# The skip term u x D as a seventeenth transposed sum, with the ends of the kernel arranged anew

**Profile.** One profiled execution on the slowest core, in us unless ns is written; L12 is line 12 of the kernel. 1 busy time (PEld: TensorE's weight loads), 2 busy tenths in 40 slices (PEclk: granted clock), 3 DMA queues, 4 the chain that ended last, 5 costly groups with the idle time before them and its releaser, 6 DMA issues.

```text
span 1085.4 us, 13767 instructions
## 1 busy us (share of the span) xinstructions
PE 954.6 (88%) x4312; PEld 603.0 (56%) x4312; DVE 908.1 (84%) x718; ACT 779.5 (72%) x1235; POOL 828.9 (76%) x430
## 2 busy tenths in 40 slices
PE   3598678787999999999999899999999888999987
PEld 2355365465665557555755466545755575646445
DVE  1568899998999989999999999998999999868500
ACT  4735776887788767878599768877798757776432
POOL 0665999888979797889988997879888997766200
PEclk9678879988999999999999999999999999999999
DMA  6445765474547456554657454745556364645100
GB/s 189 125 147 184 226 196 175 121 237 150 151 142 244 143 160 165 168 176 127 185 147 215 151 170 120 233 142 159 165 152 212 121 191 125 170 95 111 61 11 5
DMA packets 100839, 167.45 MB, mean 154 GB/s; under 512 B 12320, under 2 KB 36320, under 8 KB 100512
## 3 DMA queue, kind: packets, MB, share of 16 engines
q1 hardware_dynamic: 100768, 166.58, 51.8%
HBM read 159.19 MB, written 7.34 MB: 153 GB/s over the span
## 4 chain that ended last, share of the span: by engine, by line
PE 47%; ACT 18%; DVE 16%; issue 14%; POOL 3%; DMA 1%; SPq 0%; DVEq 0%; POOLq 0%; ACTq 0%
DVE bank_d L841 11%; PE bank_m L1029 10%; PE bank_m L959 8%; PE bank_y L1114 8%; PE bank_m L1035 6%; ACT L535 5%; ACT bank_d L650 5%; PE bank_m L1006 2%; POOL state L504 2%; PE bank_m L1014 2%; PE bank_m L1041 2%; DVE state L846 2%; DVE state L839 1%; PE bank_m L977 1%; PE bank_m L1020 1%
## 5 line engine op out<-in xcount | busy, mean ns | idle before, releaser
L504 POOL TENSOR_TENSOR state<-du,b_rows 128x1024 f32<-128x1024 f32 (+1 forms) x288 | 603.4, 2119 | 104.3 <-PE bank_y L1114 100.3
L841 DVE TENSOR_TENSOR_SCAN bank_d<-bank_d,state 128x1024 f32<-128x1024 f32 (+1 forms) x225 | 461.2, 2050 | 66.4 <-ACT bank_d L650 41.1
L650 ACT ACTIVATE bank_d<-delta,a_neg 128x512 f32<-128x512 f32 (+1 forms) x576 | 345.0, 634 | 108.9 <-DVE state L846 95.6
L1114 PEld LDWEIGHTS bank_y<-ident,state 128*128 128x128 f32 x2048 | 240.3, 146 | 82.1 <-issue 55.9
L1114 PE MATMUL bank_y<-ident,state 128*128 128x128 f32 x2048 | 262.2, 281 | 18.7 <-POOL state L509 10.4
L846 DVE TENSOR_TENSOR state<-bank_d,c_rows 128x1024 f32<-128x1024 f32 (+1 forms) x225 | 248.7, 1105 | 7.8
L509 POOL TENSOR_TENSOR state<-state,c_rows 128x1024 f32<-128x1024 f32 (+1 forms) x63 | 134.0, 2127 | 13.6 <-DVE state L839 13.3
L1035 PE MATMUL bank_m<-hidA,h_s 128*128 128x512 f32 (+1 forms) x288 | 124.6, 583 | 16.0 <-ACT relu_dt L631 8.9
L839 DVE TENSOR_TENSOR_SCAN state<-bank_d,state 128x1024 f32<-128x1024 f32 (+1 forms) x63 | 128.7, 2042 | 4.2 <-ACT bank_d L650 4.2
L959 PE MATMUL bank_m<-xnT,w_conv 128*128 128x508 f32 (+7 forms) x288 | 118.1, 560 | 6.5 <-DVE x1T L865 4.4
L1029 PE MATMUL bank_m<-hidB,h_s 128*128 128x512 f32 (+1 forms) x288 | 117.3, 561 | 2.3 <-DVE hidB L878 2.2
(11 more groups left out here) (114 smaller groups left out, 995.4 us busy)
## 6 DMA issues: line engine op xcount, KB each, us to landing
b_rows<-bc_store SPq DMA_DIRECT2D x224, 256.0 KB, 4.2
c_rows<-bc_store SPq DMA_DIRECT2D x224, 256.0 KB, 4.3
wsel<-merged SPq DMA_DIRECT2D x32, 512.0 KB, 3.5
b_rows<-bc_store SPq DMA_DIRECT2D x64, 128.0 KB, 4.1
c_rows<-bc_store SPq DMA_DIRECT2D x64, 128.0 KB, 4.2
merged<-hidA SPq DMA_DIRECT2D x8, 512.0 KB, 3.9
h_s<-in_h SPq DMA_DIRECT2D x2, 1024.0 KB, 7.6
xin<-in_x SPq DMA_DIRECT2D x7, 256.0 KB, 5.4
```

What stands on the lines that cost most here:

```text
L504: nc.gpsimd.tensor_tensor(split(unit_state(u)), du[:, d, :, :width(g)], per_half(b_rows, u), ALU.mult).then_inc(S.bx_ready, 1)
L650: ins = act.activation(split(unit_decay(u))[:, h], delta[:, d, h, :width(g)], ACT.Exp, scale=a_neg[:, h, n:n + 1])
L841: dve.tensor_tensor_scan(decay, decay, drive, 0.0, ALU.mult, ALU.add).then_inc(S.scanned, 1)
L1114: ins = pe.matmul(bank_y[:, h, s * P:(s + 1) * P], split(unit_state(u))[:, h, s * LEN:(s + 1) * LEN], ident[:, :], start=(n == 0 and s == ...
```

**Old kernel.**

| what | value |
|---|---|
| median of 3 runs | 1086.81 us (1085.54 to 1088.22) |
| the profiled execution: time, span | 1087.67 us, 1085.4 us |
| busy in the span: TensorE, VectorE, ScalarE, GpSimd | 954.6, 908.1, 779.5, 828.9 us |
| busy from 540 to 940 us, in the same order | 371.89, 376.92, 314.65, 344.50 us |
| TensorE busy from 1020 us to the end | 51.19 of 66 us |
| chain that ended last: TensorE, ScalarE, VectorE, issue, GpSimd | 47%, 18%, 16%, 14%, 3% |

**Reference program.**

```python
def step(h, inp):
    d, b, c, ut = inp
    dA = jnp.exp(d[:, :, None] * A)
    h = dA * h + (d * ut)[:, :, None] * b[:, None, :]
    y = jnp.einsum('bdn,bn->bd', h, c)
    return (h, y)
...
return ys.transpose(1, 0, 2) + u * D
...
y = y * jax.nn.silu(z)
return y @ out_proj_w.T
```

**Patch.** GpSimd writes u x D into `gated` (free at that time), half by half; TensorE sums its transposes with those of the last state, and `turn_y` no longer multiplies by the diagonal.

```diff
+            def skip(g, d):
+                wait_u(pool, g, d)
+                if g > 0:
+                    wait_filled(pool, g - 1, "out")
+                w = width(g)
+                for h in range(HALVES):
+                    ins = nc.gpsimd.tensor_scalar(gated[:, d, h, :w], (u_f, u_r)[d][:, g % 2, h, :w], c("skip_d", h), None, ALU.mult)
+                ins.then_inc(S.skipped, 1)
...
             def sum_states(u):
...
+                if n == NST - 1:
+                    pe.wait_ge(S.skipped, 2 * g + d + 1)
+                    for h in range(HALVES):
+                        for s in range(sequences(g)):
+                            pe.matmul(bank_y[:, h, s * P:(s + 1) * P], gated[:, d, h, s * LEN:(s + 1) * LEN], ident[:, :],
+                                      start=False, stop=False, is_transpose=True, skip_group_check=True)
...
             def turn_y(g, d):
                 pe.wait_ge(S.y_copied, 2 * g + d + 1)
-                wait(pe, S.skip_ready, 1)
-                w = width(g)
                 for h in range(HALVES):
-                    pe.matmul(bank_y[:, h, :w], skip[:, h], (u_f, u_r)[d][:, g % 2, h, :w], start=True, stop=False, skip_group_check=True)
```

```diff
+            sp.dma_start(col[:, :], columns).then_inc(S.small_loaded, 16)
             load_x(0)
-            for b in range(2):
-                rows = slice(64 * b, 64 * b + 64)
-                sp.dma_start(rot[rows, 0, :], delta_t[b:b + 1, :].to_broadcast([64, BATCH // 2])).then_inc(S.small_loaded, 16)
-                sp.dma_start(freq_amp[rows, 0:1], frequencies).then_inc(S.small_loaded, 16)
-                sp.dma_start(freq_amp[rows, 1:2], amplitudes).then_inc(S.small_loaded, 16)
-            sp.dma_start(col[:, :], columns).then_inc(S.small_loaded, 16)
...
             def rotation_tables():
-                act.wait_ge(S.small_loaded, 7 * 16)
+                use_table(EXP_LN)
+                act.wait_ge(S.small_loaded, 16)
...
+                use_table(SILU)
                 act.wait_ge(S.rot_dve, 4)
```

```diff
+        own = (xnT[:, 0:last_w], xnT[:, GT - last_w:], du[:, 0, 0, 0:last_w], du[:, 0, 1, 0:last_w],
+               relu_dt[:, :, :].rearrange(halves_of, c=2), log_dt[:, :, :].rearrange(halves_of, c=2))
+        shared = (gy[:, :], cT[:, :], glu_t[:, :], x1T[:, :], hidA[:, :, :], hidB[:, :, :])
...
             def take(g, name):
+                use_table(table_of(g, name))
                 wait_filled(act, g, name)
...
+    shifts = {0: FIRST_GROUP, NG - 2: NEXT_TO_LAST, NG - 1: LAST_GROUP}.get(g, {})
+    return at + shifts.get(name, 0.0)
```

More of the change, by code:

```diff
@@ L68 @@
        "w3": 74.5}
-GPS = {"power": -32.5, "residual": -13.0, "delta": (-4.0, 5.0), "inputs": (-3.5, 7.0)}
+GPS = {"power": -32.5, "residual": -11.5, "skip": (11.5, 23.5), "delta": (-4.0, 5.0), "inputs": (-3.5, 6.5)}
 BX_LEAD, WEIGH_LAG = 3, 1
@@ L76 @@
 TURN = (19.0, 36.0)
-LOADS = {"x": -38.5, "bc_store": (-7.5, 0.0), "selected": (24.0, 26.0, 28.0, 30.0), "store": 78.0}
+LOADS = {"x": -40.0, "bc_store": (-7.5, -1.0), "selected": (24.0, 26.5, 29.5, 30.0), "store": 78.0, "back": 3.0}
 ROW_LEAD, C_LEAD = 6, 3
-FIRST_GROUP = {"ur1": -3.0, "h1_1": 1.0, "h2_0": 3.5, "power": 1.5, "bc_store": 1.0, "ur0": 0.0, "z0": -8.5, "z1": -8.5,
[5 rows of a table removed]
-               "gate1": -2, "delta": -0.5, "inputs": -1, "normalise": -0.5, "gated": -1.5}
-LAST_GROUP = {"up0": 1.0, "uf1": -0.5, "h2_2": 4.5, "delta": -1, "ur0": -0.5, "h2_0": 8.5, "h2_1": 7.5, "h2_3": 0.5,
[3 rows of a table removed]
-              "bc_store": 0.5, "softplus": 1, "inputs": 0, "x1": -0.5, "normalise": -4}
+FIRST_GROUP = {"ur1": -2.5, "h1_1": 1.0, "h2_0": 3.5, "power": 3.5, "bc_store": 1.0, "ur0": -0.5, "z0": -8.0, "z1": -8.0,
[5 rows of a table added]
+               "gate1": -0.5, "delta": -0.5, "inputs": -1, "normalise": -1.0, "gated": -1.5, "back": 2, "sigmoid": -1.5}
+LAST_GROUP = {"up0": 5.0, "uf1": 4.5, "h2_2": 7.0, "delta": -1, "ur0": -0.5, "h2_0": 9.0, "h2_1": 9.5, "h2_3": 7.5,
[4 rows of a table added]
+              "scale": -0.5, "glu1": 0.5, "store": 4.5, "norm": -2, "back": 4}
+NEXT_TO_LAST = {"res": 0.0, "residual": -0.5, "copied": 0.0, "h2_1": 3.5, "glu0": 0.0, "hid1": 2, "ur1": -1, "store": -4,
[3 rows of a table added]
 FIRST, STEP, END = -48.0, 0.5, 96.0
 FILLS = tuple(FILL)
+DIRECT = {"gate": NG - 1, "h1_": NG - 1, "h2_": NG - 1}
 BY_VECTOR = ("glu0", "res", "up0", "up1", "up2", "up3", "w3")
@@ L104, in fill_plan, with direct @@
     return {(g, name): i for i, (_, g, _, name) in enumerate(sorted(order))}
+def direct(g, name):
+    return g >= DIRECT[name]
 def take_plan():
@@ L139, in wait, with build @@
         eng.wait_ge(signal, value)
-def build(nc, x, delta_t, expert_ids, amplitudes, frequencies, columns, conv_rows, w_in, w_x, w_dt, w_out, w_reduce, w_glu,
-          wi, wo, common_wi_a, common_wi_b, common_wo_a, common_wo_b,
-          experts_wi_a, experts_wi_b, experts_wo_a, experts_wo_b, w1, w2, h1, h2, w3, merged, bc_store, out):
+def build(nc, x, expert_ids, columns, conv_rows, w_in, w_x, w_dt, w_out, w_reduce, w_glu,
+          wi, wo, factors, w1, w2, h1, h2, w3, merged, bc_store, out):
     PI = float(np.pi)
@@ L219, in build @@
         base = hidB[:, 0:2, :]
+        halves_of = "p h (c t) -> p (h c) t"
+        last_w = width(NG - 1)
+        own = (xnT[:, 0:last_w], xnT[:, GT - last_w:], du[:, 0, 0, 0:last_w], du[:, 0, 1, 0:last_w],
+               relu_dt[:, :, :].rearrange(halves_of, c=2), log_dt[:, :, :].rearrange(halves_of, c=2))
+        shared = (gy[:, :], cT[:, :], glu_t[:, :], x1T[:, :], hidA[:, :, :], hidB[:, :, :])
         bank_d = [ctx.enter_context(nc.psum_tensor(f"bank_d{i}", [P, HALVES * GT], F32)) for i in range(2)]
@@ L268, in wait_hidden @@
         def wait_hidden(eng, g, name):
-            if g == NG - 1:
+            if direct(g, name):
                 wait_taken(eng, g, *all_of(name))
@@ L279, in c, with factor_room, factors_of, rooms @@
             return col[p, COLS[name] + k:COLS[name] + k + 1]
-        def factors(e):
-            room = wsel[0:2 * RANK, 2 * (e % 2):2 * (e % 2) + 2, :].rearrange("r a n -> r (a n)")
-            return room[:, 0:HID], room[:, HID:HID + FF], room[:, HID + FF:HID + 2 * FF], room[:, HID + 2 * FF:2 * HID + 2 * FF]
+        def factor_room(e):
+            return wsel[0:2 * RANK, 2 * (e % 2):2 * (e % 2) + 2, :].rearrange("r a n -> r (a n)")[:, 0:2 * (HID + FF)]
+        def factors_of(e):
+            room = factor_room(e)
+            return room[:, 0:HID], room[:, HID:HID + FF], room[:, HID + FF:HID + 2 * FF], room[:, HID + 2 * FF:]
+        def rooms(g):
+            return own if g == NG - 1 else shared
         def staged(e):
@@ L300, in pool_units, with row_of, room_of, wait_row @@
             return u // UNITS * len(POOL_UNITS) + sum(k <= u % UNITS for k in POOL_UNITS)
+        def row_of(u):
+            g, k = divmod(u, UNITS)
+            pair = 2 if PAIRS[g] < max(PAIRS) else 1
+            return sum(UNITS // (2 if PAIRS[q] < max(PAIRS) else 1) for q in range(g)) + k // pair, k % pair
+        units_of = {}
+        for v in range(TOTAL):
+            units_of.setdefault(row_of(v)[0], []).append(v)
+        def room_of(rows, u):
+            at, part = row_of(u)
+            w = width(u // UNITS)
+            return rows[:, at % ROWS, part * w:part * w + w]
+        def wait_row(eng, loaded, u):
+            at = row_of(u)[0]
+            eng.wait_ge(loaded[at % ROWS], 16 * (at // ROWS + 1))
         def wait_product(eng, u):
@@ L338, in per_half @@
         def per_half(rows, u):
-            w = width(u // UNITS)
-            return rows[:, u % ROWS, :w].unsqueeze(1).to_broadcast([P, HALVES, w])
+            return room_of(rows, u).unsqueeze(1).to_broadcast([P, HALVES, width(u // UNITS)])
         block = ctx.enter_context(nc.Block())
@@ L365, in store @@
                 first, n = 2 * first_pair(g), sequences(g)
-                sp.dma_start(out_s[:, first:first + n], tok[:, :width(g)].rearrange("l (b h) -> l b h", b=n)).then_inc(S.stored, 16)
+                sp.dma_start(out_s[:, first:first + n], rooms(g)[1][:, :width(g)].rearrange("l (b h) -> l b h", b=n)).then_inc(S.stored, 16)
             def store_bc(g, d):
@@ L377, in store_bc, with rows_from @@
                 sp.dma_start(bc_store[d, :, :width(g)], dbc[DTR:DTR + 2 * NST, :width(g)]).then_inc(stored_bc[d], 16)
+            def rows_from(u, kind, rows):
+                g, d, n = unit(u)
+                at = row_of(u)[0]
+                k, w = len(units_of[at]), width(g)
+                src = bc_store[d, kind * NST + n:kind * NST + n + k, :w].unsqueeze(0)
+                return rows[:, at % ROWS, :k * w].rearrange("p (k t) -> p k t", k=k), src.to_broadcast([P, k, w])
             def load_b(u):
                 g, d, n = unit(u)
+                at = row_of(u)[0]
                 if n == 0:
                     sp.wait_ge(stored_bc[d], 16 * g + 16)
-                wait(sp, S.bx_ready, u + 1 - ROWS)
-                w = width(g)
```

(114 more changed lines are left out.)

55 lines of the change are left out of this document (23 added, 32 removed), and 28 rows, old and new, of tables (FILL, FIRST_GROUP, LAST_GROUP, NEXT_TO_LAST).

**Outcome.** New time over old: 0.989, so faster.

The changed kernel took 1075.81 us, the median of 4 runs (1074.48 to 1076.19); the kernel before took 1087.51 us beside it (4 runs). The ratio is 0.989, with a 95% interval of 0.9869 to 0.9911: faster by 11.7 us, 1.1%, inside the forecast range, but well short of the forecast 18.8 us.

A forecast was written before the change was run, and what follows sets the result against it. Three engines were taken as nearly full mid-kernel, TensorE holding most of the chain of waits, with dependent chains at both ends. 1086.8 - 5 - 8 - 6 gave about 1068 us, range 1052 to 1084.

The forecast's parts named there:

- the middle: Wide and narrow groups between the ends: TensorE saves 19 us of turn work, of which 8 us shorten the kernel.
- the start: Beginning of the kernel: columns issued first land about 3.8 us earlier, one 1.28 us table load leaves the chain; 5 us.
- the end: Last group's chain: two 1.28 us table loads come before their waits, own rooms let it pass the group before; 6 us.
- TensorE's saving: Forward turns: eight more transposes replace the diagonal's records, 1.2 us less per wide turn, half for narrow ones; 19 us.
- the forecast's way to the other side: GpSimd's in-order queue delivers scan inputs late, 38 us fall on VectorE; about 1110 us, chance of slower 0.09.

**Why the time fell, and by less than was forecast.**

The measured gain of 11.7 us is the gain of the ends less a loss in the middle. With the diagonal put back and the new ends kept, the kernel took 1072.6 us (ratio 0.9886, interval 0.984 to 0.9932); with the new skip term alone in the old kernel it took 1092.8 us (1.006, 1.003 to 1.0089). The ends make the kernel faster, and the skip term as a seventeenth sum makes it slower. By stages of the profiled execution the start gained 11.7 us (forecast 5), the middle lost 7.1 (forecast a gain of 8), and the end gained 6.6 (forecast 6). That the time still fell inside the forecast range is partly luck: what the start gave beyond its forecast covered some of what the middle failed to give.

- The start, forecast as 5 us: 11.7 us by the first scan of group 2. The mechanism was right, the size was not. The load of the small inputs and the two table loads of 1.28 us behind it (one was counted) left the chain, and the first scan came at 33.18 us and not 39.61, 6.4 us as against 5. The other half is work that the forecast did not count: the fusing of the out layer and a merge were moved into TensorE's idle time at the start, so that the convolution of group 1 begins 12.6 us earlier. The skip term has no part in it (0.7 us when it alone is changed). TensorE's granted clock was also 0.50 for less time there, from 30.3 to 47.2 us and not from 37.1 to 67.6. How the gain divides between the packed loads, the moved merges and the clock was read from the traces and not isolated by a run.
- The middle, forecast as a gain of 8 us: a loss of 7.1 us over groups 2 to 7. This is the step that failed. TensorE's saving was counted as 19 us; its busy time fell by 10.2 us in the changed kernel and by 15.5 with the skip term alone. And "TensorE has 47% of the chain, so I count 8 us" turned a share of the chain into a rate at which saved time becomes elapsed time. TensorE's queue is in order, and the saved work stood just ahead of waits for other engines: the wait for the GELU of the out layer grew from 11.5 to 18.9 us, and that for VectorE's product ahead of the x-projection from 10.4 to 15.8 us (wide groups, 140 to 940 us). Nothing was won there, and something was lost: after the longer idle time the granted clock fell from 1.00 to 0.50, a matmul of 1.10 us took 2.05, and the scan behind came 2.1 us late. With useless matmuls put into both waits the clock stayed at 1.00 in groups 3 to 5, and these took 117.7, 117.7 and 117.6 us instead of 120.6, 121.7 and 119.0 (group 6, where it fell once more, took 119.3); with the first wait alone filled, 119.4.
- The Trainium skill, TensorE: Matmul & The Clock Gate, Part 1, describes a gate that passes half of the clock's pulses when TensorE was idle and all of them once it was busy. This trace agrees: the granted clock was 0.50 behind 4.06 us of idle time.
- Even at the full clock the seventeenth sum won nothing. The kernel before was not free of falls (0.50 from 446.7 to 449.9 us and from 480.8 to 484.0 us, for two), and its groups 3 to 6 took 118.4 and 117.0 us by turns. Without a fall a group took 117.7 us with the seventeenth sum and both waits filled, and 116.8 with the diagonal and the first wait filled; some 0.6 us of the difference are there ahead of the second filler. The forecast did not ask where the work stands in the chain: the eight more transposes stand ahead of ScalarE's copy of the sum, which waited 10.9 us for TensorE and not 3.2 (wide groups, 140 to 940 us), and ScalarE's queue hands that on to what stands behind the copy.
- The new slots have a share in the loss: with the ends alone the middle lost 3.9 us, at the same wait for the GELU, and with the skip term alone 8.5 us, at both waits. Together they lose no more than the skip term alone.
- GpSimd, the forecast's way to the other side: the worry was that its in-order queue would deliver the scans' inputs late. Its multiplications took 1.57 us and not at most 1.2, some 6.3 us in a wide group, but its idle time held them, as forecast: behind TensorE's sums it fell from 66.0 to 39.1 us. With the multiplications cut to one column the middle took 714.6 us, no less than the 712.1 of the changed kernel.
- VectorE did gain where the turn got shorter: it had waited 0.73 us for it ahead of the gate in group 4. The time was not kept: the second scan behind it waits 1.15 us for ScalarE's decays, where the kernel before has no wait. In ScalarE's queue they stand behind the late copy, a SiLU and two table loads.
- The end, forecast as 6 us: 0.9 us in the last group's scans and 5.7 us behind them. This step held in size, and with the ends alone the tail is nearly as short (59.8 us, against 64.6 before and 58.9). Of the two table loads one left the chain (1.28 us). The last group did pass the group before: in the kernel before eight matmuls (3.45 us) and a GELU (1.91 us) of that group stood between the last turn and the last group's GLU, which now starts 20.0 us after the last scan and not 23.2. The addition of 0.76 us, though, is still in the chain; only the wait of 0.91 us behind it is gone. What each of these gave, no run isolates.

What stays open: with useless matmuls in both waits the changed kernel was expected at about 1063 us and took 1069.4 (1067.5 in the profiled execution). There group 2, where TensorE did not wait, took 2.8 us more than without them, the scans of the last group took 1.9 us more, and group 6 was 1.7 us longer than the three before it. The total's interval (0.9805 to 0.9882) overlaps that of the changed kernel (0.9869 to 0.9911), so the gain is seen in the groups of one execution and not shown for the total. Why group 7, the next to last, is 3.4 us shorter in the changed kernel, and as short with the skip term alone, was not looked into.

**What to carry to other kernels.**

Before counting work saved on a busy engine, look at what that engine waits for next: if its queue is in order and the next wait is for another engine, the saving only makes that wait longer. On TensorE a longer wait can cost more than nothing: here, behind 4.06 us of it, the clock halved, and a matmul of 1.10 us took 2.05. Useless matmuls that fill the wait brought that back; where TensorE did not wait, the same filler delayed what followed by its full 3.4 us. And look at which side of another engine's step the moved work comes to stand: work put ahead of a copy holds up all that stands behind the copy in that engine's queue (here ScalarE's copies waited 10.9 us and not 3.2).

**What was not expected of the hardware.**

GpSimd multiplied 128x512 by a column in 1569 ns, while its product of two tensors of that shape (the inputs of a narrow group's unit) took 1276 ns on average: one input was not cheaper than two. The page GPSIMD Engine Reference of the Trainium skill, section 4.1, puts elementwise work with one input roughly at line rate; the trace does not agree, and the measurement decides.

Eleven executions of the kernel before spread over 11 us, and the time went with the clock: 1080.82 us at a mean granted clock of 0.956, 1084.47 at 0.95, 1091.65 at 0.945. Which of the two led the other is not shown.
